# Later folding of softmax weights, narrow sign placement in a zeroed strip, and GpSimd's fills behind the first gathers

**Profiler page.** How to read it: one execution, slowest core, us unless ns; L and a number is a source line. 1 busy time by engine, 2 the same in 40 slices (tenths; PEclk the granted TensorE clock), 3 DMA queues, 4 the chain that set the end, 5 groups by cost and what they waited for, 6 DMA issues and landing times.

```text
span 2288.0 us, 95707 instructions
## 1 busy us (share of the span) xinstructions
PE 2247.5 (98%) x42208; PEld 1315.0 (57%) x42208; DVE 2121.0 (93%) x1936; ACT 1727.6 (76%) x2379; POOL 1082.8 (47%) x536
## 2 busy tenths in 40 slices
PE   7999999999999999999999999999999999999998
PEld 3555555555555555555555555555555555555553
DVE  5889999999999999999999999999999999999983
ACT  5777777777777777777777777777777777777772
POOL 7554527535265554536446364444437546354000
PEclk9999999999999999999999999999999999999999
DMA  5112121121212212122121212212121122212103
GB/s 177 42 47 60 51 59 57 51 59 58 65 43 62 62 41 74 52 57 59 50 58 57 67 42 63 63 39 74 52 58 58 51 58 57 67 42 66 36 30 93
DMA packets 125736, 134.67 MB, mean 59 GB/s; under 512 B 79744, under 2 KB 80400, under 8 KB 124688
## 3 DMA queue, kind: packets, MB, share of 16 engines
q1 hardware_dynamic: 108432, 93.96, 13.9%
q0 software_dynamic: 16896, 34.64, 6.0%
HBM read 83.44 MB, written 45.10 MB: 56 GB/s over the span
## 4 chain that ended last, share of the span: by engine, by line
PE 89%; DVE 6%; ACT 2%; issue 1%; POOL 1%; DMA 1%; DVEq 0%; ACTq 0%; POOLq 0%
PE raw L734 73%; PE scores L746 9%; DVE products L559 3%; PE raw L705 3%; PE raw L687 2%; ACT high L425 1%; PE raw L813 1%; DVE high L577 1%; POOL x_turn L375 1%; PE raw L809 0%; DVE folded L599 0%; DVE sign_col L569 0%; ACT skewed L443 0%; DMA x_turn<-in_tables,ids_sb 0%; DMA x_mix<-x_scratch 0%
## 5 line engine op out<-in xcount | busy, mean ns | idle before, releaser
L734 PE MATMUL raw<-products,attn_wt 128*32 128x264 f32 x32768 | 1854.8, 387 | 11.9 <-DVE products L559 11.7
L734 PEld LDWEIGHTS raw<-products,attn_wt 128*32 128x32 f32 x32768 | 1058.9, 110 | 786.5 <-DVE products L559 37.2
L375 POOL DMA_INDIRECT x_turn<-in_tables,ids_sb x512 | 1038.3, 2028 | 697.3 <-PE raw L687 552.6
L559 DVE TENSOR_TENSOR products<-xt 128x2112 f32 (+1 forms) x512 | 1204.9, 2354 | 5.7 <-ACT xt L463 4.8
L425 ACT ACTIVATE low<-raw,small_sb 128x528 f32<-128x528 f32 x1024 | 718.9, 702 | 325.8 <-PE raw L734 297.5
L425 ACT ACTIVATE high<-raw,g_shift,g_size 128x528 f32<-128x528 f32 x1024 | 811.8, 793 | 143.6 <-PE raw L734 47.7
L577 DVE SCALAR_TENSOR_TENSOR high<-low,g_low,high 128x528 f32<-128x528 f32 x1024 | 743.5, 765 | 52.7 <-ACT high L425 51.8
L746 PE MATMUL scores<-high,sign_col 128*32 128x264 f32 x4096 | 252.9, 387 | 1.8 <-DVE high L577 1.8
L375 POOL DMA_INDIRECT x_last<-in_tables,ids_sb x16 | 38.9, 2429 | 326.8 <-PE raw L687 326.5
L746 PEld LDWEIGHTS scores<-high,sign_col 128*32 128x32 f32 x4096 | 126.7, 110 | 89.3 <-issue 2.3
L622 DVE TENSOR_REDUCE ao<-mixed 128x1024 f32 (+1 forms) x64 | 78.2, 1222 | 11.3 <-DVE mixed L618 7.5
(11 more groups left out here) (50 smaller groups left out, 217.6 us busy)
## 6 DMA issues: line engine op xcount, KB each, us to landing
x_scratch<-x_turn SPq DMA_DIRECT2D x128, 256.0 KB, 3.4
x_mix<-x_scratch SPq DMA_DIRECT2D x128, 256.0 KB
x_turn<-in_tables,ids_sb POOLq DMA_INDIRECT x512
weights_scratch<-folded SPq DMA_DIRECT2D x16, 512.0 KB, 2.6
w_rows<-weights_scratch SPq DMA_DIRECT2D x64, 128.0 KB, 3.6
layer_scratch<-xt SPq DMA_DIRECT2D x1, 3072.0 KB, 14.2
high<-layer_scratch SPq DMA_DIRECT2D x2, 1024.0 KB, 6.6
high<-in_gnn_t SPq DMA_DIRECT2D x4, 256.0 KB, 4.2
```

The source lines that it names most:

```text
L375: return pool.indirect_dma_start(out, None, table, bass.IndirectOffsetOnAxis(ap=ids_sb[:, at:at + 1], axis=0))
L559: dve.tensor_tensor(products[parity][:].rearrange("p (q s i) -> p q s i", q=Q, i=F), left, right, ALU.mult).then_inc(products_ready, 1)
L734: last = pe.matmul(raw[UNITS * q:UNITS * (q + 1), at_ring + c, 0:HALF], attn_wt[:, UNITS * w:UNITS * (w + 1)], products[j][:, at:at + HALF ...
```

**Starting point.**

| What | Before |
|---|---|
| median of 3 runs (lowest to highest) | 2287.51 us (2286.11 to 2288.09) |
| profiled execution's own time, and its span | 2289.84 us, 2288.0 us |
| busy share PE, DVE, ACT, GpSimd | 98%, 93%, 76%, 47% |
| PE `raw` matmuls, L734 | 32768, 1854.8 us busy |
| DVE `products`, L559 | 512, mean 2354 ns |
| DVE `high` (adding halves), L577 | 1024, mean 765 ns |
| DVE `sign_col`, L569 | 128, mean 421 ns |
| share of the chain that ended last | PE 89%, DVE 6%, ACT 2%, issue 1%, GpSimd 1%, DMA 1% |

**Computes.**

```python
inner = x[:, row] * x[:, col]                      # [2048, 528, 128]
fm = relu(einsum('bpd,ad->bpa', inner, attn_W) + attn_b)
scores = einsum('ba,bpa->bp', gnn_feature, fm)
attn = softmax(scores, axis=1)
attn_output = einsum('bp,bpd->bd', attn, inner) * 100.0
z = concatenate([gnn_feature, attn_output], axis=1)
h = concatenate([z, r_gnn_feature], axis=1)
h = relu(h @ W_top1 + b_top1); h = relu(h @ W_top2 + b_top2); y = h @ W_top3
```

**Change tried.**

`fold` is called two steps later in the same chunk and its first three small instructions become two. `place_signs` writes 4 columns for each of the 8 features instead of 32, into the middle of a strip of 60 zeroed once; `score` reads 32 columns of the strip at an offset that depends on the chunk. GpSimd fills `skewed` and `w_rows` after the gathers of chunks 2 and 3 instead of before them, and ACT waits for `skewed` at its first exponentials.

```diff
+SIGN_COLS = 2 * QCOLS - Q
+SIGN_AT = QCOLS - Q
-        sign_col = [sb(f"sign_col{i}", [P, R, PAIRED, QCOLS]) for i in range(2)]
+        sign_col = [sb(f"sign_col{i}", [P, R, PAIRED, SIGN_COLS]) for i in range(2)]
...
             gather_chunk(1)
-            pool.memset(skewed[:], 0.0).then_inc(skewed_zeroed, 1)
-            pool.memset(w_rows[:], 0.0).then_inc(w_rows_zeroed, 1)
             pool.wait_ge(ids_ready, 3)
             for v in range(2, ALL_CHUNKS):
+                if v == TURNS_HELD:
+                    pool.memset(skewed[:], 0.0).then_inc(skewed_zeroed, 1)
+                    pool.memset(w_rows[:], 0.0).then_inc(w_rows_zeroed, 1)
...
             def exp(t, h):
                 if h == 0:
+                    if t == 0:
+                        act.wait_ge(skewed_zeroed, 1)
...
             act.wait_ge(g_step, G_STEPS)
-            act.wait_ge(skewed_zeroed, 1)
...
             dve.wait_ge(onehot_made, 1)
+            for k in range(2):
+                dve.memset(sign_col[k][:], 0.0).then_inc(signs_zeroed, 1)
...
-                signs = bass.AP(signs.tensor, signs.offset, [signs.ap[0], [1, R * PAIRED], [0, QCOLS]])
-                hot = onehot[:, bass.ds(QCOLS - Q * c, QCOLS)]
-                hot = bass.AP(hot.tensor, hot.offset, [hot.ap[0], [0, R * PAIRED], [1, QCOLS]])
-                dve.tensor_tensor(sign_col[k][:].rearrange("p j a m -> p (j a) m"), signs, hot, ALU.mult
+                signs = bass.AP(signs.tensor, signs.offset, [signs.ap[0], [1, R * PAIRED], [0, Q]])
+                hot = onehot[:, QCOLS:QCOLS + Q]
+                hot = bass.AP(hot.tensor, hot.offset, [hot.ap[0], [0, R * PAIRED], [1, Q]])
+                signed = sign_col[k][:, :, :, SIGN_AT:SIGN_AT + Q].rearrange("p j a m -> p (j a) m")
+                dve.tensor_tensor(signed, signs, hot, ALU.mult
...
                 dve.wait_ge(exp_ready, 2 * t + 2)
-                dve.tensor_tensor(all_sum[:], row_sum[:, 0:1], row_sum[:, 1:2], ALU.add).then_inc(fold_step, 1)
-                dve.reciprocal(inv_sum[:], all_sum[:]).then_inc(fold_step, 1)
-                dve.tensor_scalar(inv_sum100[:], inv_sum[:], 100.0, None, ALU.mult).then_inc(fold_step, 1)
+                dve.tensor_scalar(sum100th[:], row_sum[:, 0:1], row_sum[:, 1:2], 0.01, ALU.add, ALU.mult
+                                  ).then_inc(fold_step, 1)
+                dve.reciprocal(inv_sum100[:], sum100th[:]).then_inc(fold_step, 1)
...
-                        if softmax and k == 1 and j == 1:
+                        if softmax and k == 1 and j == 3:
                             fold(t - 1)
...
+                at = SIGN_AT - Q * (n % CHUNKS)
-                            last = pe.matmul(scores[QCOLS * j:QCOLS * (j + 1), h, 0:HALF], sign_col[k][:, j, pair],
+                            last = pe.matmul(scores[QCOLS * j:QCOLS * (j + 1), h, 0:HALF], sign_col[k][:, j, pair, at:at + QCOLS],
```

More of the change, by code:

```diff
@@ L194, in build @@
         row_sum = sb("row_sum", [P, 2])
-        all_sum = sb("all_sum", [P, 1])
-        inv_sum = sb("inv_sum", [P, 1])
+        sum100th = sb("sum100th", [P, 1])
         inv_sum100 = sb("inv_sum100", [P, 1])
@@ L235, in build @@
         onehot_made = sem("onehot_made")
+        signs_zeroed = sem("signs_zeroed")
         w1_added = sem("w1_added")
@@ L290, in build @@
         ONEHOTS = 1 + Q
+        FOLD_STEPS = 3
         block = ctx.enter_context(nc.Block())
@@ L534, in _ @@
             dve.wait_ge(onehot_made, ONEHOTS)
+            dve.wait_ge(signs_zeroed, 2)
             dve.tensor_copy(w3_wide[:], bass.AP(w3_sb.tensor, w3_sb.offset,
@@ L560, in multiply, with place_signs @@
                                   left, right, ALU.mult).then_inc(products_ready, 1)
-            def place_signs(n, c, k):
+            def place_signs(n, k):
                 dve.wait_ge(scored, n + 1)
                 signs = g_sign[:, bass.ds(R * PAIRED * n, R * PAIRED)]
-                signs = bass.AP(signs.tensor, signs.offset, [signs.ap[0], [1, R * PAIRED], [0, QCOLS]])
-                hot = onehot[:, bass.ds(QCOLS - Q * c, QCOLS)]
-                hot = bass.AP(hot.tensor, hot.offset, [hot.ap[0], [0, R * PAIRED], [1, QCOLS]])
-                dve.tensor_tensor(sign_col[k][:].rearrange("p j a m -> p (j a) m"), signs, hot, ALU.mult
+                signs = bass.AP(signs.tensor, signs.offset, [signs.ap[0], [1, R * PAIRED], [0, Q]])
[3 more added lines that the diff above has]
+                dve.tensor_tensor(signed, signs, hot, ALU.mult
                                   ).then_inc(sign_ready, 1)
@@ L591, in fold @@
                 dve.wait_ge(exp_ready, 2 * t + 2)
-                dve.tensor_tensor(all_sum[:], row_sum[:, 0:1], row_sum[:, 1:2], ALU.add).then_inc(fold_step, 1)
-                dve.wait_ge(fold_step, 4 * t + 1)
-                dve.reciprocal(inv_sum[:], all_sum[:]).then_inc(fold_step, 1)
-                dve.wait_ge(fold_step, 4 * t + 2)
-                dve.tensor_scalar(inv_sum100[:], inv_sum[:], 100.0, None, ALU.mult).then_inc(fold_step, 1)
+                dve.tensor_scalar(sum100th[:], row_sum[:, 0:1], row_sum[:, 1:2], 0.01, ALU.add, ALU.mult
+                                  ).then_inc(fold_step, 1)
+                dve.wait_ge(fold_step, FOLD_STEPS * t + 1)
+                dve.reciprocal(inv_sum100[:], sum100th[:]).then_inc(fold_step, 1)
                 positive(dve, w_stored, 16 * t)
-                dve.wait_ge(fold_step, 4 * t + 3)
+                dve.wait_ge(fold_step, FOLD_STEPS * t + 2)
                 dve.tensor_scalar(folded[:], skew_read[:, 0:FM, 1:F], inv_sum100[:, 0:1], None, ALU.mult
                                   ).then_inc(fold_step, 1)
-                dve.wait_ge(fold_step, 4 * t + 4)
+                dve.wait_ge(fold_step, FOLD_STEPS * t + 3)
                 wrapped = skew_read[:, F - SHIFTS:F, F:FX].rearrange("p k i -> p i k")
@@ L631, in two_chunks @@
                         if j == 0:
-                            place_signs(n, c + k, k)
+                            place_signs(n, k)
                         if softmax and k == 1 and j == 0:
```

**Effect.** New time over old: 0.9874, so faster.

| What | Before | After |
|---|---|---|
| median (lowest to highest) | 2287.72 us (2286.11 to 2288.09) | 2258.60 us (2258.41 to 2258.82) |
| ratio, 95% interval | | 0.9874 (0.9857 to 0.9891) |
| profiled execution's own time, and its span | 2289.84 us, 2288.0 us | 2258.60 us, 2256.8 us |
| busy share PE, DVE, ACT, GpSimd | 98%, 93%, 76%, 47% | 99%, 93%, 77%, 44% |
| DVE `sign_col`, mean | 421 ns | 187 ns |

The kernel is 29.1 us faster. The profiled execution of before was some 2 us slower than its median, so the two spans differ by more, 31.2 us.

A forecast was written before the change was run, and what follows sets the result against it. The prediction took TensorE to bound the kernel, busy for 98% of the span. It subtracted 21 us for the fold's wait and 5.5 us for the start from 2287.5 us, giving 2261 us, range 2256 to 2270 us.

The forecast's parts named there:

- TensorE bounds the kernel, and only its idle stretches can be won back: Whole kernel: TensorE is busy for 98% of the span, so a gain can come only from its idle stretches.
- The fold's wait, 15 x 1.4 = 21 us: Chunks with a fold: VectorE waits up to 3.4 us for ScalarE's exponentials; moving the fold wins back 1.38 us per tile.
- The product buffers absorb the fold's own work: Pair with the fold: VectorE's work stays about half a microsecond above TensorE's pace, which four product buffers should absorb.
- The start, 5 to 6 us: Kernel start: TensorE idles 8.84 us for a gather behind two fills; moving them brings gathers up to 5 us sooner.
- The way to a slower kernel: Fold's work of some 1.9 us falls wholly on TensorE 15 times, start gains nothing: 2295 us; chance of slower 0.02.

**Why the prediction was right, and where it was too small.**

The main cause of the measured 29.1 us is that VectorE waited for ScalarE's exponentials once a tile: with the fold alone called two steps later the kernel took 2268.15 us, 19.6 us less. The second cause is the start: with GpSimd's two fills alone moved behind the gathers it took 2277.98 us, 9.8 us less. Together they make 29.4 us; the narrow signs leave no gain beside these that the runs could tell from scatter.

- **TensorE bounds the kernel, and only its idle stretches can be won back.** Right in the main: its share of the chain that ended last rose from 89% to 99%. Some 2 us of the gain were not idle time but matmuls at a low clock, as told under the start.
- **The fold's wait, 15 x 1.4 = 21 us.** Right in mechanism and nearly in size: 19.6 us alone. The pair of chunks with the fold fell from 35.29 to 33.97 us, 1.32 us in the tile shown, and in each of 15 tiles the exponentials lay ready 3.8 us or more before the fold began. Weight loads, which had waited 37.2 us in all for late products, waited for none in the steady stretch.
- **The product buffers absorb the fold's own work.** Right: the fold still takes about 2 us of VectorE, and no weight load waited for products. The forecast put VectorE's work for the pair half a microsecond above TensorE's pace, from a row of 35.19 us. That row is not the pair's work: it is a stretch of TensorE's at whose start, 191.94 us, VectorE had all but ended the fold, and in which it made up for its wait. The figure came out nearly right even so: VectorE's own two chunks with a fold, from 285.60 to 321.94 us in the kernel after, hold 34.43 us of work against TensorE's 33.97 us. The forecast also counted on the narrower signs' and merged instructions' saving here. It was not needed: with the fold alone moved and signs still 32 columns wide, the same chunks held 34.98 us, and no weight load waited either. With the fold left where it was, that saving gained 7.6 us, 5.7 us of it in the pairs with a fold, as less work followed the wait; the two gains do not add, since they remove the same late products.
- **The start, 5 to 6 us.** This is the term that was mis-sized: it measured 9.8 us alone. The step that failed is that the gathers come "up to 5 us sooner", the fills' own length. They ended 10.0 us sooner, 29.16 instead of 39.16 us: 5.8 us because the queue began earlier, and 4.2 us because its eight gathers took less time, four of them 0.94 us each, mostly before VectorE's first multiplies, where single ones had taken 3.00 and 3.65 us. So TensorE's idle stretch of 8.84 us went whole, and so did the fallen clock behind it: 256 matmuls took 14.45 us instead of 17.12 us. These two make 11.5 us, more than 9.8 us, since the profiled execution of before lies 2 us above its median; in the run with the fold alone moved, whose start is that of before, they were 7.51 us and 2.1 us.
- **The way to a slower kernel**, the fold's work falling wholly on TensorE, did not happen in any tile.

The sum, 2261 us, came out 2.4 us too high: the start was about 4 us too small, the fold some 1.4 us too large. That it came so close is in part luck, since the two errors offset each other.

That the slow gathers were slow because of VectorE's multiplies was not tested by a run of its own; it rests on the times in the last section.

**What to carry to other kernels.**

When an engine with work to spare stands waiting for another's result, moving the consumer behind work that is ready may do more than making it shorter: here a move of two steps gained 19.6 us, and making the work shorter added nothing measurable to it. Compare the time at which the result is ready with the new place, and check that buffers hide the consumer's own work there. At the start of a kernel, put nothing in front of the loads that the bounding engine waits for next: a fill can cost more than its own length, through slower loads and a lower clock behind the idle time.

**What the runs showed of the hardware.**

**Gathers beside multiplies.** GpSimd's gather instruction has a shortest time of 0.94 us, but in the kernel before its median was 1.96 us and its longest 3.68 us. In that profile VectorE has no instruction from 35.85 to 46.14 us, and the gathers that start between 36.97 and 44.46 us take 0.94 us each. The one that starts at 33.01 us takes 3.65 us; VectorE's multiply, with two inputs in SBUF, runs from 33.17 to 35.5 us under it, and the placing of signs to 35.85 us:

```profile
27.13 0.82 DVE L577 SCALAR_TENSOR_TENSOR high<-low,g_low,high 128x528 f32<-128x528 f32 x1 [1.05 <-ACT high L425]
...
33.17 2.35 DVE L559 TENSOR_TENSOR products<-xt 128x2112 f32<-128x2112 f32 x1
35.43 0.42 DVE L569 TENSOR_TENSOR sign_col<-g_sign,onehot 128x256 f32<-128x256 f32 x1
46.14 0.77 DVE L577 SCALAR_TENSOR_TENSOR high<-low,g_low,high 128x528 f32<-128x528 f32 x1 [10.29 <-ACT high L425]
```

The slow gathers end 0.8 us after VectorE's instruction does: this one at 36.66 us, and the one that starts at 29.71 us at 32.71 us, behind a multiply that ends at 31.89 us. Over the whole of that profile, 163 gathers had a two-input multiply of VectorE (the placing of signs is one too) running 0.1 us after their start; 159 of them ended 0.5 to 0.8 us after such an instruction, and four took under 1 us, as did the one at 30.19 us in the run with the larger fill back in front, beside a multiply from 30.26 us. The adding of halves, whose two inputs are in SBUF too, did not hold gathers up in this way: the one that starts at 27.21 us took 0.94 us, and the 41 that ran beside such additions alone took 0.94 to 1.35 us, 0.95 us at the median. GpSimd's fill of `w_rows` took 3.53 us with VectorE idle for most of it (the run with that fill back in front) and 3.54 us beside a multiply and additions of halves (the kernel after).

The Trainium skill, page "SBUF — State Buffer", section "Who interferes with whom", says that a VectorE instruction with two SBUF inputs contends with a GpSimd instruction that reads SBUF, and not with one that only writes it. The traces agree for the multiply, with gathers of 0.94 against 3.65 us, and for the fill, with 3.53 against 3.54 us; for the adding of halves they do not, since gathers beside it took 0.95 us at the median.

**The clock after idle time.** Four profiles show an idle stretch of TensorE at this place, of 3.69, 6.01, 7.51 and 8.84 us. In all four the granted clock stood at 0.50 of full speed, the lower of its two levels of 1.2 and 2.4 GHz, over a window of 5 us in which the idle stretch ended or which followed it, and the next 256 matmuls took 16.64, 15.67, 16.55 and 17.12 us, against 14.45 us where TensorE had not been idle. The price, 1.2 to 2.7 us, did not follow the length of the idle stretch.
